# Queries and keys of an attention block in two float32r parts, with four heads in one stack of 128 partitions

### What is the reference?

```python
q = (xn @ Wq + bq).reshape(B, T, H, D // H)      # B, T, D = 4, 1024, 128; H = 16
k = (xn @ Wk + bk).reshape(B, T, H, D // H)
v = (xn @ Wv + bv).reshape(B, T, H, D // H)
attn = jnp.einsum('bnhd,bmhd->bnmh', q, k) * scale
w = jax.nn.softmax(attn, axis=2)
y = jnp.einsum('bnmh,bmhd->bnhd', w, v).reshape(B, T, D)
...
x = x + attention(layernorm(x))
x = x + ffn(layernorm(x))       # 2 shared experts, 8 routed ones with the best 2 weighed, 128 -> 512 -> 128, gelu
```

### What does the change do?

Queries and keys are split into two float32r parts instead of three bf16 ones, with three products instead of six, so a head takes 24 rows and, with the rows of the maxima, a group of 32 partitions. Four heads make a stack, and there are four stacks of float32 width instead of eight of bf16. All of them are built on TensorE, in 12 builds of two matmuls each instead of six of three; the DRAM scratch, its stores and the loads of stacks are gone, as are two large memsets. ScalarE copies 12 builds instead of 6, and rounds three first parts; VectorE makes the three second parts. The matmuls of `scores` and `shifted` take float32r operands from 32 rows instead of bf16 operands from 64. The units come in natural order, the matrices `picks` are a third of their size in DRAM traffic, the experts 4 to 9 are fetched from unit 0 on instead of unit 4, and the matmuls of the values stand in another place.

```diff
-UNIT = [(g, p) for g in range(GROUPS) for p in range(2)] + [(g, p) for g in range(GROUPS) for p in range(2, PAIRS)]
+UNIT = [(g, 4 * j + i) for g in range(GROUPS) for j in range(PAIRS // 4) for i in range(4)]
...
-PARTS = 3
-Q_PARTS, K_PARTS = (0, 0, 0, 1, 2, 1), (2, 1, 0, 0, 0, 1)
-Q_AT, K_AT = (slice(0, 3), slice(3, 6, 2), slice(4, 5)), (slice(2, 5), slice(1, 6, 4), slice(0, 1))
+
+PARTS = 2
+Q_PARTS, K_PARTS = (0, 0, 1), (0, 1, 0)
 PRODUCTS = len(Q_PARTS)
 STACK = PRODUCTS * DH
-SIDE = 64
-STACK_AT = (DH, SIDE + DH)
-
-BUILT = 2
+SIDE = 32
+STACK_AT = tuple(SIDE * a + DH for a in range(HEADS))
+
+
+BUILT = 1
+STACKS = H // HEADS
 BUILDS = 3
 
-BUILD_BEHIND = (0, 1, 2)
+FIRST_BUILDS = 3
+BUILD_BEHIND = {0: (3, 4), 1: (5, 6), 2: (7, 8), 3: (9, 10), 4: (11,)}
...
-        stacks = sb("stacks", [P, PAIRS, SHARE + T], BF16)
-        qs, ks = stacks[:, :, 0:SHARE], stacks[:, :, SHARE:SHARE + T]
+        stacks = sb("stacks", [P, STACKS, SHARE + T], F32)
+        qs, ks = (stacks[:, :, cols].bitcast(F32R) for cols in (slice(0, SHARE), slice(SHARE, SHARE + T)))
...
-        build_places = (o_ps, bank[3], bank[4], o_ps, bank[4], bank[5])
+        build_places = (o_ps, bank[2], o_ps, *(place for _ in range(STACKS - 1) for place in (bank[4], bank[5], bank[6])))
...
-                    row = SIDE * a + part
-                    eng.dma_start(stacks[row:row + 1, p, g * QUERIES:(g + 1) * QUERIES], mparts[:, u % MAX_RING, part, a, :]
-                                  ).then_inc(rows_in[u % MAX_RING], 16)
-
-        def load_stacks(eng, p):
-            for a, row in enumerate(STACK_AT):
-                head = (2 * p + a) * DH
-                eng.dma_start(stacks[row:row + STACK, p, :], scr[:, head:head + DH, :]).then_inc(stack_in[p - BUILT], 16)
...
-            sp.dma_start(picks_in[:, :, :, :, :], picks).then_inc(picks_here, 16)
...
-            rows = slice(BUILT * 2 * DH, P)
-
-            def store(cols, parts, places, out):
-                n = cols.stop - cols.start
-                for part, at in enumerate(places):
-                    times = len(range(PRODUCTS)[at])
-                    src = parts[rows, part, :].unsqueeze(1).to_broadcast([rows.stop - rows.start, times, n])
-                    sp.dma_start(scr[at, rows, cols].rearrange("j r n -> r j n"), src).then_inc(out, 16)
-
-            sp.wait_ge(parts_ready, 1)
-            store(slice(0, SHARE), q_parts, Q_AT, q_out)
-            sp.wait_ge(parts_ready, 3)
-            store(slice(SHARE, SHARE + T), k_parts, K_AT, k_out)
-
-            send_rows(sp, 0)
-            sp.wait_ge(ones_set, 2)
-            sp.wait_ge(q_out, 16 * PARTS)
-            sp.wait_ge(k_out, 16 * PARTS)
-            for u in range(1, UNITS):
+            for u in range(UNITS):
                 send_rows(sp, u)
-                if u < PAIRS - LOADED_EARLY:
-                    load_stacks(sp, LOADED_EARLY + u)
-                elif u < PAIRS - LOADED_EARLY + EXPERTS - FETCHED_EARLY:
-                    fetch(FETCHED_EARLY + u - PAIRS + LOADED_EARLY)
-
+                if u < EXPERTS - FETCHED_EARLY:
+                    fetch(FETCHED_EARLY + u)
...
-            G.memset(qs[:, BUILT:, :].bitcast(F32), 0.0).then_inc(ones_set, 1)
-            G.memset(ks[:, BUILT:, :].bitcast(F32), TWO_ONES).then_inc(ones_set, 1)
-            pool.wait_ge(picks_here, 16)
-            for p in range(BUILT):
-                G.tensor_scalar(pick[:, p, :, :, :], picks_in[:, p, :, :, :], 1.0, 1.0, ALU.mult, ALU.mult).then_inc(pick_ready, 1)
...
-            part0(0)
-            part0(1)
-            part1(0)
-            part0(2)
-            part1(1)
-            part1(2)
+            for n in range(3):
+                part0(n)
...
-            for n in range(BUILT * BUILDS):
+            for n in range(STACKS * BUILDS):
...
-            act.wait_ge(ones_set, 2)
-            act.wait_ge(q_out, 16 * PARTS)
-            act.wait_ge(k_out, 16 * PARTS)
-            for p in range(BUILT, LOADED_EARLY + 1):
-                load_stacks(act, p)
...
-            def remainder(n):
-                src = q_parts[:, 0, :] if n == 0 else k_parts[:, 0, (n - 1) * HALF:n * HALF]
-                held(V.scalar_tensor_tensor(rest[:, n, :], (q_place, *k_places)[n], column("bq" if n == 0 else "bk"), src,
-                                            ALU.add, ALU.subtract), part0_done, n + 1).then_inc(rest_done, 1)
-
-            def part2(n):
-                at = lambda i: q_parts[:, i, :] if n == 0 else k_parts[:, i, (n - 1) * HALF:n * HALF]
-                held(V.tensor_tensor(at(2), rest[:, n, :], at(1), ALU.subtract), part1_done, n + 1).then_inc(parts_ready, 1)
...
+            def part1(n):
+                high, low = (q_parts[:, i, :] if n == 0 else k_parts[:, i, (n - 1) * HALF:n * HALF] for i in range(PARTS))
+                held(V.scalar_tensor_tensor(low, (q_place, *k_places)[n], column("bq" if n == 0 else "bk"), high.bitcast(F32),
+                                            ALU.add, ALU.subtract), part0_done, n + 1).then_inc(parts_ready, 1)
...
-                p, i = divmod(n, BUILDS)
-                if i == 0:
-                    pe.wait_ge(pick_ready, p + 1)
-
-                pe.wait_ge(parts_ready, i + 1)
-                if n == 3:
-                    pe.wait_ge(built, 1)
-                elif n == 4:
-                    pe.wait_ge(built, 3)
-                elif n == 5:
-                    pe.wait_ge(v_ready, 1)
+                j, i = divmod(n, BUILDS)
+
+                if n < FIRST_BUILDS:
+                    pe.wait_ge(parts_ready, i + 1)
+                    after(pe, built, n - 1)
+                else:
+                    after(pe, built, n - 2 if n > 2 * BUILDS - 1 else 0)
+                    pe.wait_ge(*((parts_ready, 3), (v_ready, 1), (v_ready, 2))[i])
+                rows = slice(SIDE * j, SIDE * (j + 1))
                 for part in range(PARTS):
-                    src = q_parts[:, part, :] if i == 0 else k_parts[:, part, (i - 1) * HALF:i * HALF]
-                    last = mm(build_places[n][:, :], pick[:, p, min(i, 1), part, :], src,
+                    src = q_parts[rows, part, :] if i == 0 else k_parts[rows, part, (i - 1) * HALF:i * HALF]
+                    last = mm(build_places[n][:, :], pick[rows, min(i, 1), part, :], src,
                               start=(part == 0), stop=(part == PARTS - 1))
                 last.then_inc(build_full, 1)
 
-            keep_warm(WARM_STACKS, bank[1])
-            for n in range(BUILDS):
-                build(n)
-
+            values(0)
+            pe.wait_ge(pick_ready, 1)
+            build(0)
+            build(1)
+            values(1)
+            build(2)
...
-                if g == 0:
-                    if p < BUILT and tile == 0:
-                        pe.wait_ge(built, BUILDS * p + 2 + of_keys)
-                    elif p >= BUILT and d == 0:
-                        pe.wait_ge(stack_in[p - BUILT], 16 * 2)
+                if g == 0 and p % 2 == 0 and tile == 0:
+                    pe.wait_ge(built, BUILDS * (p // 2) + 2 + of_keys)
                 for a in range(2):
-                    rows = slice(SIDE * a, SIDE * (a + 1))
-                    ins = mm(slots[n % SLOTS][:, a, :], qs[rows, p, g * QUERIES + tile:(g + 1) * QUERIES:GTILES],
-                             ks[rows, p, of_keys * HALF:(of_keys + 1) * HALF], start=True, stop=True)
+                    rows = head_rows(p, a)
+                    ins = mm(slots[n % SLOTS][:, a, :], qs[rows, p // 2, g * QUERIES + tile:(g + 1) * QUERIES:GTILES],
+                             ks[rows, p // 2, of_keys * HALF:(of_keys + 1) * HALF], start=True, stop=True)
                     if a == 0:
                         held(ins, slot_read, n - SLOTS + 1)
                 ins.then_inc(s1_full, 1)
...
-                        rows, c = slice(SIDE * a, SIDE * (a + 1)), 2 * d + i
-                        ins = mm(ring[m % 3][:, i * QUERIES:(i + 1) * QUERIES], ks[rows, p, c * P:(c + 1) * P],
-                                 qs[rows, p, g * QUERIES:(g + 1) * QUERIES], start=True, stop=True)
...
-                if n in BUILD_BEHIND:
-                    build(BUILDS + BUILD_BEHIND.index(n))
-                elif n > BUILD_BEHIND[-1]:
-                    pe.wait_ge(built, BUILDS + 1)
+                for i in BUILD_BEHIND.get(n, ()):
+                    build(i)
+                if n not in BUILD_BEHIND:
                     keep_warm(WARM_MAXIMA, o_ps)
-            pe.wait_ge(v_ready, 2)
+            pe.wait_ge(built, STACKS * BUILDS)
```

More of the change, by code:

```diff
@@ L14 @@
 import math
-import struct
 from contextlib import ExitStack
@@ L89 @@
 COPY_O_BEHIND = 2 * STEPS + STEPS
-PARTS = 3
-Q_PARTS, K_PARTS = (0, 0, 0, 1, 2, 1), (2, 1, 0, 0, 0, 1)
-Q_AT, K_AT = (slice(0, 3), slice(3, 6, 2), slice(4, 5)), (slice(2, 5), slice(1, 6, 4), slice(0, 1))
+PARTS = 2
+Q_PARTS, K_PARTS = (0, 0, 1), (0, 1, 0)
 PRODUCTS = len(Q_PARTS)
 STACK = PRODUCTS * DH
-SIDE = 64
-STACK_AT = (DH, SIDE + DH)
-BUILT = 2
+SIDE = 32
```

(117 more changed lines are left out.)

### What does the profiler show before the change?

The page is one execution under the profiler, slowest core; times in us unless marked ns, Lnnn a source line. Parts: engine busy times, 40 slices in busy tenths (PEclk is TensorE's granted clock), DMA queues, the critical chain, the costliest instruction groups (busy, mean ns, idle before and its releaser), DMA issues.

```text
span 204.8 us, 4322 instructions; the slowest of 8 cores (201.2 to 204.8 us)
## 1 busy us (share of the span) xinstructions
PE 182.3 (89%) x1423; PEld 100.9 (49%) x1423; DVE 152.0 (74%) x289; ACT 135.5 (66%) x287; POOL 98.3 (48%) x189
## 2 busy tenths in 40 slices
PE   6599960999995999999999988799899999999993
PEld 2263210333331233323333421378799998889992
DVE  2778990699894698989899660348896996679995
ACT  2266500788883688888888684467577879786870
POOL 7378585188558577777778220000322340025530
PEclk9998886588886588888888886768888888999999
DMA  4899433112324322340000000000500000500001
GB/s 107 227 319 301 126 107 84 38 7 55 74 89 105 103 52 54 104 106 0 4 2 0 4 0 3 0 2 2 208 0 0 6 2 2 205 0 3 0 7 45
DMA packets 18077, 13.07 MB, mean 64 GB/s; under 512 B 9896, under 2 KB 14088, under 8 KB 18056
## 3 DMA queue, kind: packets, MB, share of 16 engines
q1 hardware_dynamic: 17732, 11.92, 21.0%
q10 hardware_dynamic: 324, 0.88, 1.4%
HBM read 10.72 MB, written 2.05 MB: 62 GB/s over the span
## 4 chain that ended last, share of the span: by engine, by line
PE 67%; DMA 8%; DVE 7%; ACT 5%; issue 5%; SPq 3%; POOL 2%; POOLq 0%; DVEq 0%; ACTq 0%
PE o_ps L1119 18%; PE slot L1087 8%; PE ring L1103 8%; PE slot L1160 5%; DMA stacks<-mparts 5%; PE slot L1163 4%; PE slot L1162 4%; PE ring L1202 4%; PE ring L1204 4%; PE ring L1205 4%; ACT probs L641 3%; SPq L383 3%; DMA x_res<-x 2%; POOL negmax L512 2%; DMA w_raw<-w 2%
## 5 line engine op out<-in xcount | busy, mean ns | idle before, releaser
L641 ACT ACTIVATE probs<-ring 128x512 f32<-128x512 f32 x128 | 69.6, 597 | 33.4 <-PE ring L1103 33.2
L767 DVE TENSOR_REDUCE halfmax<-slot 128x2 f32<-128x1024 f32 x64 | 77.7, 1225 | 18.3 <-PE slot L1087 15.3
L1119 PE MATMUL o_ps<-probs,vst 128*32 128x256 f32 x512 | 48.9, 462 | 3.5 <-ACT probs L641 3.5
L938 DVE TENSOR_TENSOR hid_low<-hid,hid_high 128x256 fp32r<-128x256 f32 (+1 forms) x68 | 37.2, 571 | 10.6 <-ACT hid_high L656 10.6
L653 ACT ACTIVATE hid<-slot,given 128x256 f32<-128x256 f32 (+1 forms) x68 | 32.2, 514 | 10.5 <-PE slot L1163 10.2
L1103 PE MATMUL ring<-stacks 64*128 64x256 bf16 x256 | 29.5, 314 | 8.8 <-DMA stacks<-mparts 8.8
L1087 PE MATMUL slot<-stacks 64*128 64x512 bf16 x128 | 29.0, 449 | 0.1
L1103 PEld LDWEIGHTS ring<-stacks 64*128 64x128 bf16 x256 | 15.8, 102 | 19.6 <-issue 14.1
L512 POOL TENSOR_SCALAR negmax<-halfmax 128x1 f32<-128x1 f32 x64 | 17.1, 288 | 16.3 <-DVE halfmax L767 16.3
L544 POOL TENSOR_TENSOR acc<-acc,gated 128x256 f32<-128x256 f32 (+1 forms) x11 | 10.4, 943 | 28.8 <-DVE gated L961 28.8
L1202 PE MATMUL ring<-hid_high,w_high 128*128 128x256 f32 (+1 forms) x68 | 22.2, 326 | 1.2 <-DVE hid_low L938 1.1
(11 more groups left out here) (151 smaller groups left out, 233.2 us busy)
## 6 DMA issues: line engine op xcount, KB each, us to landing
w_raw<-w SPq DMA_DIRECT2D x20, 256.0 KB, 3.1
gate_in<-gates_scr SPq DMA_DIRECT2D x2, 640.0 KB, 4.9
stacks<-mparts SPq DMA_DIRECT2D x64, 0.5 KB, 2.0
stacks<-scr ACTq DMA_DIRECT2D x6, 144.0 KB
stacks<-scr SPq DMA_DIRECT2D x6, 144.0 KB
picks_in<-picks SPq DMA_DIRECT2D x1, 768.0 KB, 8.6
gate_in<-gates_scr SPq DMA_DIRECT2D x2, 384.0 KB, 4.6
scr<-k_parts SPq DMA_DIRECT2D x1, 576.0 KB, 3.8
```

Source lines behind the costliest of these rows:

```text
L641: held(A(probs[:, u % PROBS_RING, 2 * d + a, :], ring[m % 3][:, :], ACT.Exp, scale=SCALE), s2_full, m + 1).then_inc(exp_done, 1)
L767: held(V.tensor_reduce(halfmax[:, u % MAX_RING, :, tile, of_keys], slots[n % SLOTS][:, :, :], AX.X, ALU.max, negate=True), s1_full, n + 1) ...
L938: ins = V.tensor_tensor(hid_low[:, n % 2, k, 0:size], hid[:, n % 2, k, 0:size], hid_high[:, n % 2, k, 0:size].bitcast(F32), ALU.subtract). ...
L1119: last = mm(o_ps[VCOLS * h:VCOLS * (h + 1), 0:QUERIES], vst[:, c, head, :], probs[:, u % PROBS_RING, c // 2 * 2 + a, at], start=(c == 0), ...
```

### How long did it take before?

| | |
|---|---|
| time, median of 3 runs | 206.39 us (206.28 to 206.51) |
| the profiled execution: its own time | 206.57 us |
| its span, slowest core | 204.8 us |
| spans of the eight cores | 201.2 to 204.8 us |
| PE (TensorE matmul) busy | 182.3 us, 89% |
| DVE (VectorE) busy | 152.0 us, 74% |
| ACT (ScalarE) busy | 135.5 us, 66% |
| POOL (GpSimd) busy | 98.3 us, 48% |
| mean granted TensorE clock, eight cores | 0.818 to 0.833 |

### Faster or slower?

Change in run time: +16.2%.

The changed kernel takes 240.14 us, median of 4 executions (238.91 to 245.89), against 206.33 us for the kernel before (204.79 to 206.51, 4 executions). The ratio is 1.162, 95% interval 1.152 to 1.172: slower by 34 us. In the longest execution (245.89 us) one die's four cores had a lower mean clock than the other's, 0.626 to 0.632 against 0.677 to 0.706, and the ratio leaves it out. The profiled execution of the changed kernel took 238.91 us, its slowest core spans 237.4 us, and the eight cores span 231.7 to 237.4 us. The mean granted TensorE clock of the cores is 0.675 to 0.716; before it was 0.818 to 0.833.

What follows compares the result with a forecast made beforehand. The prediction took TensorE to bound the kernel, at 1.30 us a step. Its terms, 206.4 - 7.3 (start) - 2.4 (second stall) + 5 (float32r steps), gave 201.7 us; it forecast 201.5 us, between 195 and 211.

Steps and rivals of the forecast that it cites:

- The float32r price: In each attention step: float32r shifted matmuls instead of bf16 cost 0.08 us more a step, 5 us over 64 steps.
- The start: TensorE's 6.41 us wait until 35.59 for the first maxima's rows: first shifted scores start near 28.3, 7.3 us saved.
- The second stall: TensorE's 2.39 us wait before 64.79, from GpSimd awaiting expert weights: fetching them from unit 0 saves 2.4 us.
- The way to the slower side: Attention steps: float32r matmuls don't overlap or weight loads stand open, 0.25 us a step, 16 us, 212.7 us; slower 0.27.

### Why was the prediction wrong?

It forecast 201.5 us, between 195 and 211, and the kernel took 240.14 us. (Its terms add up to 201.7; the 0.2 us to the forecast belong to no term.)

**The clock was not in the sum.** This is the main cause of the loss. The prediction priced the step in times read at the clock of the kernel before and took that clock as given. But the matmuls of scores (for the row maxima) and shifted (with the maximum subtracted) went from 64 rows each, which side by side fill the array's 128, to 32 each, which fill half. With that alone done to the kernel before, in bf16 and with nothing else touched, the granted clock of attention fell from 0.81 to 0.50 (the lower level, 1.2 GHz), a step grew from 1.30 to 1.98 us, and the kernel took 233.68 us against 207.21: 26.5 of the 34 us. With 64 rows read by the changed kernel's float32r matmuls, two heads at once and the same number of instructions, the clock was 1.00 in the profiled execution, the step 1.24 us and the kernel 198.80 us (208.66 us in a second execution, in which four cores were near 0.82). With 32 rows, steps that began at 1.00 lost it: a full-array matmul of zeros ahead of each of the first nine pairs of scores brought five of eight cores into the steps at 1.00, and all eight were at 0.50 from 40 to 130 us. Whether four heads of 32 rows side by side, which would fill the 128, would hold the clock was not tried. The weigh matmuls (by the values) show the clock at its plainest, as nobody touched them: 0.67 us a step at 0.81, 1.01 at 0.50.

The rest of the loss can be read by comparing the profiled spans of the changed kernel (237.4 us) and of the old one with 32 rows (231.7 us). The change starts its shifted scores 4.6 us earlier, needs 3.9 us more from there to the last scores, and 6.4 us more from the last scores to the experts (28.2 against 21.8). The last is the clock again: in the bf16 kernel it was back at 0.81 at 147 us, on the changed kernel's slowest core it stayed at 0.50. On five other cores of the changed kernel it came back there, so this part is in some measure chance, and what decides it stays open.

**The float32r price, 0.08 us a step, was of the right size for the steps, by luck.** At the same clock of 0.50 and with 32 rows in both, the step average is 1.99 us in bf16 (nine steps, 91.95 to 109.85) and 2.06 in float32r (eight steps, 89.69 to 106.13). It is made of two parts that the prediction did not have. Three steps in four are 0.18 us longer, all of it in scores. Each fourth is 0.24 shorter than in bf16, since its scores and its shifted matmuls belong to different halves of a stack and start together. At 0.81, read in the changed kernel with two full-array matmuls of zeros ahead of each pair of scores, the same parts are 0.38 us for scores against 0.26, 0.36 for shifted against 0.37, and 0.49 for both together in each fourth step against 0.63: about 0.05 us a step on average. The Trainium skill, page "TensorE: Matmul & The Clock Gate", section "The mechanism", says that matmuls in different row groups run side by side; that fourth step agrees, with 1.74 us against 2.16 at 0.50. The prediction looked for the price in the shifted matmuls, by the pace of 0.13 us of the experts' ones, and in the steps it was nil there: 0.56 against 0.55. It falls on whichever of the two comes first behind weigh or the transposes: in the last nine steps, which have no scores ahead of the shifted matmuls, those took 0.72 us against 0.53 in bf16, both at 0.50.

**The start: 7.3 us forecast, 5.0 measured.** The loads of stacks are gone and so is the wait for the rows of the first maxima. The DMAs of these rows were all issued by 26.2 us and with the usual 2.0 us were in at about 28.2, where the prediction had put them. But TensorE came to them only at 30.57, because at clock 0.50 each of the pairs of scores that go ahead of the first step, with the two matmuls of zeros that keep TensorE busy behind it, took 1.69 us (26.60 to 28.29).

**The second stall: 2.4 us forecast from fetching experts' weights earlier, not shown.** It isn't in the changed kernel, but at half clock TensorE is so late that nothing has to wait for it. In the changed kernel made to read 64 rows, at clock 1.00, three waits for the DMA of the rows of maxima stand ahead of the shifted scores, at 38.55, 51.25 and 63.07 us, 2.32, 1.06 and 1.24 us long. So fetching earlier did not free attention of such waits.

**The way to the slower side was the wrong one.** It was that float32r matmuls would not overlap, 0.25 us a step, 212.7 us. They do overlap; and no rival had the clock in it.

Would the sum have held with the clock held? By the only kernel that had the change and the clock without added work, not to its full size. With 64 rows read, cores at a mean clock of 0.81 to 0.84 span 204.8 to 207.1 us where those of the kernel before on the same chip at 0.82 to 0.84 span 202.1 to 205.5; cores near 0.96 span 192.0 to 197.3 us against 192.3 to 196.5. That is no gain. Part of the reason is in the profile: the start still falls to 0.50 there and saves 3.9 us (31.74 for 35.59), the three waits take 4.6, no step is a short one, as both halves of a stack are always in use, and at clock 1.00 VectorE's maxima, 1.23 us each, are nearly the whole step of 1.24. How the rest divides at 0.81 was not profiled and stays open, as does what the change would bring with 64 rows in its builds as well.

### What carries over to other kernels?

Before a duration is carried over from a trace, ask what the change does to the work per cycle of the whole array, not only to the number and length of matmuls: packing operands into fewer rows can be free in cycles and cost the clock. Read the granted clock of the stretch first; if an untouched group of matmuls got longer too, it is the clock and not the edited lines. And try the suspected property alone in the old kernel, where an edit of two row slices reproduced 26.5 of the 34 us. And look at every core, not only the slowest: with the added matmuls ahead of the first nine pairs, the slowest core had lost the clock before the steps, and only five others show that the steps lose it.

### What did the runs show of the hardware?

- A TensorE that is busy all the time can be at the lower clock level: 20.00 of 20.00 us busy at 0.50, in bf16 (19.94) as in float32r, where scores and shifted read 32 rows; with the same float32r instructions on 64 rows it was at 1.00. Behind a wait of 2.3 us the clock fell in the latter as well (at 40 us), and was back by 44.
- More work can raise the clock: with two matmuls of zeros, 128 rows by 512 columns, in each step of the changed kernel, no core was at 0.50 in the steps behind 40 us, and cores at 1.00 spanned 210 to 217 us, 15 to 27 us less than the cores without the added work (231.7 to 237.4). With one, the same program was at 0.81 on one core and at 0.50 on another for 100 us.
- The upper level comes as 1.00 or as 0.81, by the core and the execution: in executions of the kernel before on one chip, cores have mean clocks near 0.96 and span mostly 192 to 197 us, or near 0.82 and span mostly 202 to 206. They go in pairs rather than by die: in one execution cores 6 and 7 had 0.97 and 0.95 and the other six 0.82 to 0.84. The Trainium skill, page "TensorE: Matmul & The Clock Gate", section "Seeing it yourself", tells of a limiter at 13/16 of the clock (0.81) once three cores of a die run dense matmuls. The windows agree with its figure; that it takes a whole die they do not show, as cores 0 and 1 were at 1.00 while cores 2 and 3 of the same die were at 0.81. What sets it off was not tried here.
- In the half-clock step, bf16 scores of 512 columns took 0.41 us for two heads and float32r ones 0.60, while the shifted matmuls of 256 columns behind them took the same in both, 0.56 and 0.55. With no scores ahead of them they took 0.53 and 0.72.
